# Latent attention: three searches at odd heads and one at even heads, in place of two at each

### What does this kernel compute?

```python
ct_q = x @ Wd_q_w + Wd_q_b
query = heads(ct_q @ Wu_q_w + Wu_q_b) + heads(_rope(ct_q @ Wq_r_w + Wq_r_b, cos, sin))
ct_kv = x @ Wd_kv_w + Wd_kv_b
key = heads(ct_kv @ Wu_k_w + Wu_k_b) + heads(_rope(x @ Wk_r_w + Wk_r_b, cos, sin))
value = heads(ct_kv @ Wu_v_w + Wu_v_b)
attn = jnp.einsum('bhqd,bhkd->bhqk', query, key) / scale
attn = jax.nn.softmax(attn, axis=-1)
out = jnp.einsum('bhqk,bhkd->bhqd', attn, value)
return out @ Wo_w + Wo_b          # added to x by the caller
```

### Which lines change?

The range of searches issued at head h begins one later at even h and ends one later at odd h. At h = 7 to 14 the searches were 0-1, 2-3, 4-5, 6-7, 8-9, 10-11, 12-13, 14-15; now they are 0-2, 3, 4-6, 7, 8-10, 11, 12-14, 15. Nothing else differs, and VectorE's and ScalarE's programs stay as they are.

```diff
         if ahead >= 1:
             if h == 3:
                 at_keys_pe(pe, p, b + 1)
             elif h == 5:
                 at_queries_pe(pe, p, b + 1)
             if 7 <= h < NH - 1:
-                for f in range(2 * (h - 7), 2 * (h - 6)):
+                for f in range(2 * (h - 7) + (h + 1) % 2, 2 * (h - 6) + h % 2):
                     at_search_pe(pe, p, b + 1, 1 - par, f)
             if h == 12:
                 at_maxima_rows_pe(pe, p, b + 1, 0)
```

### What does the profiler show before the change?

How to read it: one execution, slowest core, us unless ns; L and a number is a source line. 1 busy time by engine, 2 the same in 40 slices (tenths; PEclk the granted TensorE clock), 3 DMA queues, 4 the chain that set the end, 5 groups by cost and what they waited for, 6 DMA issues and landing times.

```text
span 1945.9 us, 35739 instructions
## 1 busy us (share of the span) xinstructions
PE 1627.2 (84%) x9980; PEld 1232.4 (63%) x9981; DVE 1230.3 (63%) x3877; ACT 689.2 (35%) x1296; POOL 587.2 (30%) x927
## 2 busy tenths in 40 slices
PE   4759993889893699649999978889888888999999
PEld 3549992455552599548888855445445444788888
DVE  4547885466654588737677656665566663567675
ACT  1115551222120355313333323554445544333333
POOL 3644675567745276633123010000000000000000
PEclk9659996898895799869999987997899997899999
DMA  7111212000100122132333300000000000242432
GB/s 223 38 57 48 64 50 70 23 21 29 35 20 33 55 57 62 54 107 82 107 96 81 109 12 1 1 1 0 0 0 0 0 0 1 65 127 65 114 82 71
DMA packets 89693, 100.23 MB, mean 52 GB/s; under 512 B 13427, under 2 KB 60404, under 8 KB 89205
## 3 DMA queue, kind: packets, MB, share of 16 engines
q1 hardware_dynamic: 78134, 79.50, 14.4%
q0 software_dynamic: 8192, 16.79, 2.9%
q10 hardware_dynamic: 3264, 2.75, 0.5%
HBM read 77.24 MB, written 21.76 MB: 51 GB/s over the span
## 4 chain that ended last, share of the span: by engine, by line
PE 61%; DVE 15%; POOL 9%; issue 8%; ACT 3%; DMA 2%; SPq 1%; POOLq 1%; DVEq 1%; ACTq 0%
PE bk L1195 7%; PE bk L693 6%; PE bk L2003 6%; PE bk L1171 4%; PE bk L1172 4%; PE bk L1173 4%; PE bk L686 3%; PE bk L1976 3%; POOL sb_sb_ L566 3%; PE bk L1990 2%; POOL xs L397 2%; DVE sb_sc L2279 2%; PE bk L1927 2%; PE bk L675 2%; PE bk L677 2%
## 5 line engine op out<-in xcount | busy, mean ns | idle before, releaser
L125 POOL TENSOR_TENSOR sb_ln_ve<-sb_ln_mv,sb_eps 128x2 f32<-128x2 f32 (+1 forms) x48 | 14.4, 300 | 906.3 <-DVE sb_ln_mv L117 906.2
L1247 ACT ACTIVATE sb_sb_<-bk 128x512 f32<-128x512 f32 (+1 forms) x224 | 133.9, 598 | 340.8 <-PE bk L1173 320.7
L2279 DVE TENSOR_REDUCE sb_sc<-bk 128x2 f32<-128x512 f32 x256 | 162.1, 685 | 136.9 <-PE bk L1976 136.5
L1195 PEld LDWEIGHTS bk<-sb_wd,sb_sc 128*128 128x128 f32 (+1 forms) x1792 | 234.6, 192 | 19.9
L1195 PE MATMUL bk<-sb_wd,sb_sc 128*128 128x128 f32 (+1 forms) x1792 | 235.9, 275 | 0.0
L2175 ACT ACTIVATE sb_sa<-bk 128x512 f32<-128x512 f32 x256 | 149.1, 598 | 150.6 <-PE bk L1990 149.2
L1355 DVE TENSOR_TENSOR sb_sc<-sb_sb_,bk 128x512 f32<-128x512 f32 (+1 forms) x224 | 153.9, 687 | 69.6 <-ACT sb_sb_ L1247 28.6
L2003 PE MATMUL bk<-sb_sa,sb_sb_ 128*32 128x256 f32 x1024 | 158.7, 436 | 0.0
L693 PE MATMUL bk<-sb_w2c,sb_sb_ 128*128 x1152 | 152.1, 275 | 0.0
L693 PEld LDWEIGHTS bk<-sb_w2c,sb_sb_ 128*128 128x128 f32 x1152 | 140.0, 192 | 0.2
L566 POOL DMA_INDIRECT sb_sb_<-ys,sb_take_row x128 | 124.1, 969 | 42.9 <-issue 34.4
(11 more groups left out here) (305 smaller groups left out, 3473.2 us busy)
## 6 DMA issues: line engine op xcount, KB each, us to landing
sb_w1l_f<-wdr SPq DMA_DIRECT2D x48, 256.0 KB, 3.9
sb_sc<-xs SPq DMA_DIRECT2D x144, 64.0 KB, 1.9
ys<-sb_sc SPq DMA_DIRECT2D x36, 256.0 KB, 2.3
sb_w1l_f<-wdr SPq DMA_DIRECT2D x32, 224.0 KB, 4.2
sb_w1l_f<-wdr SPq DMA_DIRECT2D x32, 128.0 KB, 4.5
sb_g2b<-wdr SPq DMA_DIRECT2D x16, 256.0 KB, 5.3
sb_w1l_f<-wdr SPq DMA_DIRECT2D x16, 192.0 KB, 3.7
sb_c2b<-wdr SPq DMA_DIRECT2D x16, 192.0 KB, 4.7
```

Of the source, the lines that this page charges most:

```text
L1195: ins = pe.matmul(bank[:, j * P:(j + 1) * P], p.hT[0:m, c % HRING, j * P:(j + 1) * P], p.wd[0:m, c * D:(c + 1) * D], start=(c in (0, NSH) ...
L1247: act.activation(p.sg[0:m, c % 2, :], p.bk[c % 2][0:m, :], ACT.Silu).then_inc(p.silu_d.sem, 1)
L2279: dve.tensor_reduce(p.at_m[:, t, :].rearrange("p (q r) -> p q r", r=HQ)[:, q:q + 2, pair % HQ], p.bk[SEARCH_BANKS[f % 3]][:].rearrange("p ...
```

### How fast was the old version?

| | before |
|---|---|
| time, median of 3 runs | 1953.69 us (1949.76 to 1956.31) |
| the profiled execution's own time | 1947.71 us |
| its span in the profile | 1945.9 us |
| mean granted clock of TensorE | 0.885 of full speed |
| TensorE (PE) busy, whole span | 1627.2 us (84%) |
| VectorE (DVE) busy | 1230.3 us (63%) |
| ScalarE (ACT) busy | 689.2 us (35%) |
| GpSimd (POOL) busy | 587.2 us (30%) |
| in 1410 to 1470 us: PE, DVE, ACT busy of 60 us | 49.86, 38.44, 30.74 us, granted clock 0.97 |
| in 1290 to 1350 us: PE, DVE, ACT busy of 60 us | 53.39, 35.52, 27.94 us, granted clock 0.80 |

### What did the forecast say?

The prediction took VectorE's serial work, ending with search 15's maximum, to set the batch; 15 batches gaining 0.3 us each took 1953.7 us to 1949.2 us, between 1941 and 1958 in 8 cases of 10.

### What happened to the run time?

The kernel now needs 1.0% more time.

The changed kernel takes 1971.34 us (median of 10 runs, 1957.46 to 1974.06), the kernel before, in runs beside it, 1950.24 us. The ratio is 1.010, 95% interval 1.0074 to 1.0126: slower by about 1%, 21 us.

What follows compares the result with a forecast made beforehand.

Steps and rivals of the forecast that it cites:

- 15 x 0.3 = 4.5 us: Fifteen batches search ahead, each gaining 0.3 us over both clock levels, so 1953.7 us falls to 1949.2 us.
- VectorE's chain, and in it the end of search 15's maximum, sets the batch: Whole batch of two tiles, 28.2 us at full clock: the last maximum releases the projection and so sets the period.
- the prediction's sum: Behind the values: one maximum of 0.65 us stays, its search an estimated 0.25 us later, leaving 0.4 us a batch.
- search 2 gains nothing: At head 8: moving search 2 earlier brings no gain, since VectorE adds the attention's output first.
- searches 6 and 10 make the scores of heads 10 and 12 slip by 0.6 and 0.5 us: TensorE waits for search 3's maximum, delaying head 10's scores about 0.6 us; search 10 holds TensorE up about 0.5 us.
- 0.4 us a batch are left at full clock: Ahead of the projection: with search 14 done early, a batch at full clock gets 0.4 us shorter.
- I take 0.3 us over both clock levels: Per batch: the 0.4 us gain cut to 0.3 us, as TensorE's work fills more gaps at the lower clock.
- The forecast's way to a slower kernel: Score slips of 0.6 and 0.5 us don't drain before head 14; exponentials carry 0.4 us into the next batch: 1960 us.

Runs made afterwards that it cites:

- the first six experiments: VectorE add in the changed kernel (1962.2 us) and in the kernel before (1939.2); moved alone: search 14 (1936.4), 2/6/10 (1962.4), 10 (1960.1), 6 (1972.8).

### Why was the prediction wrong?

The forecast was a gain of 15 x 0.3 = 4.5 us; measured was a loss of 21 us, 1971.3 against 1950.2 us. The main cause of the loss is TensorE's clock: it was granted at its lower level, 1.2 GHz, for longer. Over the runs the changed kernel's mean granted clock is 0.873 against 0.889, which is 501 us at the lower level against 433 (twice the missing share of the clock, times the time). In the kernel before, a batch with 13.7 us at the lower level (by the trace's clock records) takes 33.04 us and one at full clock 28.21, so a microsecond there costs 0.35 us; in the changed kernel the same 13.7 us cost 5.4 us, or 0.39 each. In the two profiled executions the 14 batches between the first and the last have 58 us more at the lower level (140 against 82, by the clock records of the traces), which cost 20 to 23 us at these prices, less 14 x 0.25 = 3.5 us that the order gains at full clock: 17 to 20 us, where 19.3 were measured. Over the whole of all runs the 68 us more come to 24 to 27 us, less 4: 20 to 23 us, where 21 were measured. This second sum is an estimate, as other readings give a lower price. Among the kernels whose batch at full clock takes 28.2 to 28.3 us, 393 us at the lower level go with 1931.9 us and 524 with 1972.8, 0.31 each; a line through 29 runs of the kernel before gives 0.2, by which some 10 us of the loss would be left over.

**That VectorE's chain, and in it the end of search 15's maximum, sets the batch: right for the kernel before.** With search 14 alone moved ahead of the scores of head 14, a batch at full clock went from 28.23 to 27.81 us and the kernel from 1946.8 to 1936.4 us. Nothing slips at head 14 there, so the prediction's sum would have given the whole 0.65 us of one maximum; as in the changed kernel, TensorE's values end last ahead of the projection.

**That search 2 gains nothing and that searches 6 and 10 make the scores of heads 10 and 12 slip by 0.6 and 0.5 us: right, within 0.1 us.** Counted from search 0, the scores of head 10 came 0.5 us later and those of head 12 0.5 us later; the scores of head 14, and the search behind the values that follow them, came 0.25 us later, as estimated. Search 2 was not moved alone. With searches 2, 6 and 10 moved and 14 left, and with search 10 alone, a batch took 28.5 us.

**That 0.4 us a batch are left at full clock: too high.** The changed kernel's batches went from 28.23 to 27.98 us, 0.25 us. Search 15's maximum did end 0.34 us earlier counted from search 0, but then TensorE's values of heads 14 and 15 were the last to end before the projection. The prediction had let VectorE alone set that point. This mistake is worth 2 us of 22.

**"I take 0.3 us over both clock levels": here it failed.** The step allowed for the lower level making the order's gain smaller, and took for granted that the chip would grant the two levels in the old proportion. It didn't: the time at the lower level went from 433 to 501 us. Moving search 6 alone shows this by itself: a batch at full clock stayed at 28.17 us, and the kernel took 1972.8 us at a mean clock of 0.867, 25 us more than the kernel before beside it with nothing lost at full clock. A smaller share of the step failed too: in a batch with 13.7 us at the lower level, the new order doesn't gain but loses 0.34 us (33.38 against 33.04 us). TensorE has no idle time ahead of the projection there in either kernel, so an earlier maximum gains nothing.

**The forecast's way to a slower kernel, scores slipping and carried into the next batch: not what happened.** It needs longer batches at full clock, and the changed kernel's are shorter. The slip does lengthen them where search 14 stays behind the values: 28.5 us with searches 2, 6 and 10 moved.

Why the order moves the clock is open. That a denser batch alone brings it down is refuted: with search 14 alone moved, TensorE is busy for 0.85 of a batch at full clock, more than the changed kernel's 0.84, and the clock is 0.891. Repeating search 4's matmuls inside a wait added TensorE work and took the kernel before from 1947.2 to 1931.9 us, and the kernel with search 6 alone moved from 1972.8 to 1956.1 us. That standing at heads 7 to 9 brings it down fits these two, but in the second the clock still fell behind 4 us in which TensorE was busy for 3.84. The Trainium skill, "TensorE: Matmul & The Clock Gate", section "A second HAM failure mode: psum-queue depth-cycling", tells of a kernel in which frequent short idle times between groups of matmuls make the clock go back and forth. By that rule the trace agrees in part: the longest wait of TensorE for the keys is 1.7 us, the clock goes back and forth between its two levels all through the stage, and filling one wait of 0.77 us raised the mean clock from 0.889 to 0.898.

The traces do show where the difference lies: in the falls of the clock that begin 19 to 20 us behind the first matmul of a projection, just behind the work of heads 7 to 9. In the kernel before these are 3 of 8 falls, and they last longest (batches of 33 us, where other falls cost 1.5 and 2 us, batches of 29.7 and 30.2 us). They hold 51 of the stage's 82 us at the lower level; in the changed kernel 82 of 140 us, with search 6 alone moved 102 of 157, with search 14 alone moved 14 of 68, and with search 4 repeated in the kernel before none of 39. With search 6 moved and search 4 repeated they are back, 120 of 148 us, so that wait alone does not decide them. Each of these is one trace of one execution. The length of a batch and the waits in it changed together in these kernels, and the runs can't separate the two.

### What carries over to other kernels?

In a loop whose clock goes up and down, set batches at full clock beside each other first, and then compare the time spent at the lower level: the first says what the order does, the second can be several times as large and of the other sign. A forecast of a few tenths of a microsecond a batch should carry a range that allows the share of the lower level to move by a tenth or more. A move of work that gains by the schedule should be tried one piece at a time: of the four moves here, one gained 10 us and two others lost 12 us and 25 us when made alone. And before an added instruction is read as a longer chain, the trace should show that it runs in no wait: here 0.28 us of added work delayed the next instruction by 0.08 us at most.

### What did the runs show that was not expected?

- Adding work made the kernel before faster: about 0.65 us of matmuls a batch inside a wait gave 1931.9 us for 1947.2.
- Gains and losses don't add up: search 6 moved alone costs 25 us, search 10 alone 12 us, but 2, 6 and 10 together 16 us. Search 14 alone gains 10 us, but with 2, 6 and 10 it gains nothing (ratio to before 1.010 with it, 1.0084 without).
- The kernel before itself spread from 1933.5 to 1964.7 us over the runs beside the first six experiments, with clocks from 0.874 to 0.906; low times go with high clocks (a run of 1933.5 us had 0.905, one of 1957.8 us 0.881).
